# The high part of the attention probabilities as a packed tile in six of eight steps

## What was changed

Eight steps form a pattern. In steps 2, 3 and 6 ScalarE takes the exponential twice, once into a packed bfloat16 tile and once into the float32 tile. In steps 0, 4 and 7 VectorE casts the float32 tile into the packed one. In steps 1 and 5 the high part stays the upper half of the float32 word. The ring of eight float32 tiles becomes a ring of three for the six steps with a packed tile, and two tiles for the other two. The low part is a plain difference, without the factor 0.99725.

```diff
@@ -17,7 +17,6 @@
 DC = D // 128
 SHIFT = 6.0
 HEADROOM = 64.0
-PSCALE = 1.0 - 0.00275
 KB = 1024
 
 NCH = NTOK // 512
@@ -31,6 +30,34 @@
 LB = 4
 PRING = 8
 NPC = 64
+
+
+def phi_by_act(i):
+    return i % 8 in (2, 3, 6)
+
+
+def phi_by_dve(i):
+    return i % 8 in (0, 4, 7)
+
+
+def phi_is_upper(i):
+    return i % 8 in (1, 5)
+
+
+def count(pick, i):
+    full, rest = divmod(i + 1, 8)
+    return full * sum(pick(j) for j in range(8)) + sum(pick(j) for j in range(rest))
+
+
+def has_phi(i):
+    return not phi_is_upper(i)
+
+
+def phi_slot(i):
+    return count(has_phi, i % 8) - 1
+
+
+SHARED = [i for i in range(NS) if has_phi(i)]
 
 
 def chunk_tiles(c):
@@ -196,9 +223,10 @@
         qh = [sb(f"qh{i}", 8 + 32 * i, [128, NQ], BF) for i in range(2)]
         ql = [sb(f"ql{i}", 12 + 32 * i, [128, NQ], BF) for i in range(2)]
         vh = [sb(f"vh{i}", 16 + 32 * i, [128, 32, 128], BF) for i in range(2)]
-        pat = (24, 28, 56, 196, 128, 132, 136, 140)
-        p32 = [sb(f"p32{i}", o, [128, 1024], F32) for i, o in enumerate(pat)]
-        pup = [b[:].bitcast(BF).rearrange("p (n two) -> p n two", two=2) for b in p32]
+        pring = [sb(f"pring{i}", o, [128, 1024], F32) for i, o in enumerate((24, 28, 56))]
+        pwide = [sb(f"pwide{i}", o, [128, 1024], F32) for i, o in enumerate((196, 128))]
+        pupper = [b[:].bitcast(BF).rearrange("p (n two) -> p n two", two=2) for b in pwide]
+        phi = [sb(f"phi{i}", 132 + 2 * i, [128, 1024], BF) for i in range(6)]
         ysa = sb("ysa", 60, [128, 512], F32)
         ysb = sb("ysb", 62, [128, 512], F32)
         plo = [sb(f"plo{i}", 144 + 2 * i, [128, 1024], BF) for i in range(PRING)]
@@ -286,6 +314,8 @@
         s_hd = [sem(f"s_hd{i}") for i in range(2)]
         s_vd = [sem(f"s_vd{i}") for i in range(2)]
         s_S = sem("s_S")
+        s_phE = sem("s_phE")
+        s_phC = sem("s_phC")
         s_p32 = sem("s_p32")
         s_plo = sem("s_plo")
         s_BC = sem("s_BC")
@@ -355,6 +385,12 @@
 
         def kp_of(i):
             return i % NKP
+
+        def p_full(i):
+            return pwide[i % 8 // 4][:] if phi_is_upper(i) else pring[(count(has_phi, i) - 1) % 3][:]
+
+        def p_high(i):
+            return pupper[i % 8 // 4][:, :, 1] if phi_is_upper(i) else phi[phi_slot(i)][:]
 
         blk = g.enter_context(nc.Block("all"))
 
@@ -431,7 +467,12 @@
 
             def pv_hi(i):
                 h, kp, n = head_of(i), kp_of(i), i // NKP
-                tensor.wait_ge(s_p32, i + 1)
+                if phi_by_act(i):
+                    tensor.wait_ge(s_phE, count(phi_by_act, i))
+                elif phi_by_dve(i):
+                    tensor.wait_ge(s_phC, count(phi_by_dve, i))
+                else:
+                    tensor.wait_ge(s_p32, i + 1)
                 if i % SPH == 0:
                     tensor.wait_ge(s_vd[h % 2], 16 * (h // 2 + 1))
                 a, b = acc[2 * n % 3], acc[(2 * n + 1) % 3]
@@ -441,7 +482,7 @@
                     elif n >= 2:
                         tensor.wait_ge(s_ab, n - 1)
                     for j in range(2):
-                        tensor.matmul(a, vh[h % 2][:, kp + 16 * j], pup[i % PRING][:, j * 512:(j + 1) * 512, 1],
+                        tensor.matmul(a, vh[h % 2][:, kp + 16 * j], p_high(i)[:, j * 512:(j + 1) * 512],
                                       start=(j == 0), stop=False)
                     return
                 if kp == 1:
@@ -453,7 +494,7 @@
                     for half, dst in enumerate((a, b)):
                         rows = slice(64 * half, 64 * half + 64)
                         op = tensor.matmul(dst, vh[h % 2][rows, kp + 16 * j],
-                                           pup[i % PRING][rows, j * 512:(j + 1) * 512, 1],
+                                           p_high(i)[rows, j * 512:(j + 1) * 512],
                                            start=(kp == 1 and j == 0 and half == 1),
                                            stop=(kp == NKP - 1 and j == 1),
                                            tile_position=(64 * half, 0))
@@ -482,7 +523,7 @@
                     kp = kp_of(i)
                     for j in range(2):
                         js = slice(j * 512, (j + 1) * 512)
-                        for part, src in enumerate((pup[i % PRING][:, js, 1], plo[i % PRING][:, js])):
+                        for part, src in enumerate((p_high(i)[:, js], plo[i % PRING][:, js])):
                             q = 32 * (2 * j + part)
                             op = tensor.matmul(ps_c[q:q + 32, :], ones32[:], src,
                                                start=(kp == 0), stop=(kp == NKP - 1),
@@ -663,10 +704,19 @@
                 if i == 0:
                     scalar.wait_ge(s_nsh, 1)
                 scalar.wait_ge(s_S, i + 1)
-                if i >= PRING:
-                    scalar.wait_ge(s_BC, (i - PRING) // G + 1)
-                scalar.activation(out=p32[i % PRING][:], in_=ps_s[i % 2][:], func=AF.Exp,
-                                  scale=0.125, bias=nsh[:, h // 2:h // 2 + 1]).then_inc(s_p32, 1)
+                shift = nsh[:, h // 2:h // 2 + 1]
+                if phi_by_act(i):
+                    if i >= PRING:
+                        scalar.wait_ge(s_BC, (i - PRING) // G + 1)
+                    scalar.activation(out=p_high(i), in_=ps_s[i % 2][:], func=AF.Exp,
+                                      scale=0.125, bias=shift).then_inc(s_phE, 1)
+                if phi_is_upper(i):
+                    if i >= PRING:
+                        scalar.wait_ge(s_BC, (i - PRING) // G + 1)
+                elif count(has_phi, i) > 3:
+                    scalar.wait_ge(s_plo, SHARED[count(has_phi, i) - 4] + 1)
+                scalar.activation(out=p_full(i), in_=ps_s[i % 2][:], func=AF.Exp,
+                                  scale=0.125, bias=shift).then_inc(s_p32, 1)
 
             def evac_a(n):
                 scalar.wait_ge(s_A, n + 1)
@@ -953,11 +1003,23 @@
                     if r == 12:
                         ln_lo(c + 1, 1)
 
+            def cast_hi(i):
+                vector.wait_ge(s_p32, i + 1)
+                if i >= PRING:
+                    vector.wait_ge(s_BC, (i - PRING) // G + 1)
+                vector.tensor_copy(p_high(i), p_full(i)).then_inc(s_phC, 1)
+
             def split_lo(i):
-                vector.wait_ge(s_p32, i + 1)
-                vector.scalar_tensor_tensor(out=plo[i % PRING][:], in0=p32[i % PRING][:], scalar=PSCALE,
-                                            in1=pup[i % PRING][:, :, 1],
-                                            op0=ALU.mult, op1=ALU.subtract).then_inc(s_plo, 1)
+                if phi_by_dve(i):
+                    vector.wait_ge(s_phC, count(phi_by_dve, i))
+                else:
+                    vector.wait_ge(s_p32, i + 1)
+                    if phi_by_act(i):
+                        vector.wait_ge(s_phE, count(phi_by_act, i))
+                    if i >= PRING:
+                        vector.wait_ge(s_BC, (i - PRING) // G + 1)
+                vector.tensor_tensor(out=plo[i % PRING][:], in0=p_full(i), in1=p_high(i),
+                                     op=ALU.subtract).then_inc(s_plo, 1)
 
             def evac_sums(n):
                 vector.wait_ge(s_BC, (n + 1) * NKP // G)
@@ -1006,6 +1068,8 @@
                                             in1=ah[:, hs], op0=ALU.add, op1=ALU.subtract).then_inc(s_al, 1)
 
             for i in range(NS):
+                if phi_by_dve(i):
+                    cast_hi(i)
                 split_lo(i)
                 if i >= NKP:
                     if i % NKP == 4:
```

## What the kernel has to compute

```python
xn = layernorm(x)                          # x: (4, 4096, 1024) float32
attn = softmax(q @ k.T * 64**-0.5)         # 16 heads of 64
x = x + proj(attn @ v) + ffn(xn)           # ffn: two of eight experts, gelu, mean
```

## Baseline

| what | value |
|---|---|
| median of 3 runs | 3920.44 us (3384.35 to 4003.57) |
| profiled execution, its time | 3384.44 us |
| profiled execution, span of its slowest core | 3382.9 us |
| granted TensorE clock, all cores | 0.996 to 0.998 |
| PE busy, whole span | 3321.7 us (98%) |
| DVE busy, whole span | 1785.9 us (53%) |
| ACT busy, whole span | 1502.7 us (44%) |
| busy in 1000 to 1100 us: PE, DVE, ACT | 99.21, 79.94, 72.07 us |
| busy in 1300 to 1400 us: PE, DVE, ACT | 98.56, 82.88, 73.13 us |
| busy in 1800 to 1900 us: PE, DVE, ACT | 99.14, 78.03, 71.00 us |

### One profiled run, no edit

One profiled execution on the slowest core, in us unless ns is written; L12 is line 12 of the kernel. 1 busy time (PEld: TensorE's weight loads), 2 busy tenths in 40 slices (PEclk: granted clock), 3 DMA queues, 4 the chain that ended last, 5 costly groups with the idle time before them and its releaser, 6 DMA issues.

```text
span 3382.9 us, 64782 instructions; the slowest of 8 cores (3378.9 to 3382.9 us)
## 1 busy us (share of the span) xinstructions
PE 3321.7 (98%) x25868; PEld 1424.5 (42%) x26088; DVE 1785.9 (53%) x1809; ACT 1502.7 (44%) x1552; POOL 163.6 (5%) x141
## 2 busy tenths in 40 slices
PE   7899999999999999999999999999999999999999
PEld 3344444444444443444444444444444444444444
DVE  6442342443477878878787887877882111000000
ACT  2221221221477777777777777777773222000000
POOL 1221231110000000000000000000000000000000
PEclk9999999999999999999999999999999999999999
DMA  8466376652610212202122021210202653431311
GB/s 240 113 194 190 118 208 167 170 181 84 200 38 4 56 49 52 52 2 65 39 53 52 3 64 39 53 52 4 63 27 70 205 174 125 156 112 32 112 32 32
DMA packets 135765, 311.18 MB, mean 92 GB/s; under 512 B 24984, under 2 KB 74136, under 8 KB 122416
## 3 DMA queue, kind: packets, MB, share of 16 engines
q1 hardware_dynamic: 130736, 290.22, 29.6%
q0 software_dynamic: 4736, 16.80, 1.9%
HBM read 201.43 MB, written 105.54 MB: 91 GB/s over the span
## 4 chain that ended last, share of the span: by engine, by line
PE 97%; issue 1%; DMA 1%; DVE 0%; ACT 0%; another core or an unknown queue 0%; SPq 0%; DVEq 0%; ACTq 0%
PE ps_s L427 21%; PE ps_a L455 9%; PE ps_c L487 7%; PE ps_a L477 5%; PE ps_x L455 4%; PE ps_s L400 3%; PE ps_s L401 3%; PE ps_s L402 3%; PE ps_x L477 2%; PE ps_s L397 2%; PE ps_s L396 2%; PE ps_s L398 2%; PE ps_s L514 2%; PE ps_s L535 2%; PE ps_s L537 2%; PE ps_s L515 2%
## 5 line engine op out<-in xcount | busy, mean ns | idle before, releaser
L958 DVE SCALAR_TENSOR_TENSOR plo<-p 128x1024 bf16<-128x1024 f32 x1024 | 1202.7, 1219 | 319.1 <-ACT p L668 317.3
L668 ACT ACTIVATE p<-ps_s,nsh 128x1024 f32<-128x1024 f32 x1024 | 1132.6, 1115 | 415.2 <-PE ps_s L427 406.5
L455 PE MATMUL ps_a<-p,vh 64*128 64x512 bf16 x2580 | 588.9, 384 | 0.0
L427 PE MATMUL ps_s<-qh,kh 64*128 64x512 bf16 x2048 | 397.8, 379 | 4.2 <-ACT p L668 3.5
L427 PE MATMUL ps_s<-qh,kl 64*128 64x512 bf16 x2048 | 396.5, 376 | 0.0
L427 PE MATMUL ps_s<-ql,kh 64*128 64x512 bf16 x2048 | 395.9, 375 | 0.0
L455 PE MATMUL ps_x<-p,vh 64*128 64x512 bf16 x1260 | 384.1, 384 | 0.0
L487 PE MATMUL ps_c<-p,ones 128*32 128x512 bf16 x2048 | 282.6, 395 | 1.0 <-issue 1.0
L487 PE MATMUL ps_c<-plo,ones 128*32 128x512 bf16 x2048 | 265.1, 379 | 0.0
L427 PEld LDWEIGHTS ps_s<-qh,kh 64*128 64x128 bf16 x2048 | 112.9, 92 | 324.9 <-issue 291.6
L455 PEld LDWEIGHTS ps_a<-p,vh 64*128 64x128 bf16 x2580 | 186.9, 94 | 144.5 <-issue 0.9
(11 more groups left out here) (252 smaller groups left out, 4700.7 us busy)
## 6 DMA issues: line engine op xcount, KB each, us to landing
xn<-xN SPq DMA_DIRECT2D x32, 512.0 KB, 10.2
xt<-xT SPq DMA_DIRECT2D x16, 1024.0 KB, 14.3
V_s<-vt SPq DMA_DIRECT2D x16, 1024.0 KB, 5.2
vh<-V_s SPq DMA_DIRECT2D x16, 1024.0 KB, 11.8
wst<-wblk SPq DMA_DIRECT2D x24, 512.0 KB, 8.3
WH_s<-eoh SPq DMA_DIRECT2D x40, 256.0 KB, 4.3
WL_s<-eol SPq DMA_DIRECT2D x40, 256.0 KB, 5.1
KH_s<-ehi SPq DMA_DIRECT2D x64, 128.0 KB, 5.5
```

The source lines that it names most:

```text
L427: op = tensor.matmul(ps_s[i % 2][:, j * 512:(j + 1) * 512], k_[h % 2][rows, ks], q_[h % 2][rows, qs], start=(t == 0), stop=(t == 2), tile_ ...
L455: op = tensor.matmul(dst, vh[h % 2][rows, kp + 16 * j], pup[i % PRING][rows, j * 512:(j + 1) * 512, 1], start=(kp == 1 and j == 0 and half ...
L668: scalar.activation(out=p32[i % PRING][:], in_=ps_s[i % 2][:], func=AF.Exp, scale=0.125, bias=nsh[:, h // 2:h // 2 + 1]).then_inc(s_p32, 1)
L958: vector.scalar_tensor_tensor(out=plo[i % PRING][:], in0=p32[i % PRING][:], scalar=PSCALE, in1=pup[i % PRING][:, :, 1], op0=ALU.mult, op1= ...
```

## Forecast, written ahead of the run

The prediction took TensorE to bound the attention stage, with ScalarE and VectorE drawing level after the change. A 34 us gain from packed reads, against some 35 us of new waits, gave 3386 us beside 3384 us, range 3345 to 3450 us.

## Measured

Run time went up by 1.6%.

The changed kernel is slower: 1.0158 times the kernel before, 95% interval [1.0129, 1.0188]. Its profiled execution took 3437.47 us, against 3384.44 us before, so 53 us were added. (The medians over all executions, 3512.26 us for the changed kernel and 3652.89 us for the one before, also hold executions in which a die ran at a lower granted clock; the ratio leaves these out.) In the profiled execution the granted clock is 0.996 to 0.999 on all cores, where it was 0.996 to 0.998.

A forecast was written before the change was run, and what follows sets the result against it.

The forecast's parts named there:

- TensorE sets the time and the packed read saves 34 us: Attention stage: TensorE limits; reading the high part packed saves 0.27 us in eight steps, 128 times, 34 us.
- The exponential costs 1.11 us and the split keeps its time: ScalarE: three added exponentials in eight steps at 1.11 us, 9.3 to 12.7 us; VectorE's two-source split stays at 1.22 us.
- The cast costs 0.80 us: VectorE: three added casts in eight steps at 0.80 us each, priced as one-source float operations, 10.4 to 12.8 us.
- the strongest other side: Cast at the split's 1.2 us: VectorE limits at 14.1 us per eight steps, about 3530 us; no separate chance given.
- The three engines stand level at 12.7 to 12.8 us in eight steps, and waits of 0.3 us take the gain back: TensorE and ScalarE at 12.7 us, VectorE 12.8 us; new waits on ScalarE, 0.1 to 0.6 us, cost some 35 us.
- The remark that the waits would come above all where a block is evacuated: New waits on ScalarE were expected above all in steps that also evacuate a block, within the 0.1 to 0.6 us.
- Time: Whole kernel: 3386 us beside 3384 us; chances: faster by over 2% 0.05, within 2% 0.79, slower by over 2% 0.16.

## Afterwards

### Why the prediction was wrong

**The main cause.** The slowdown is TensorE waiting for the added work of both helper engines, mostly where that work meets the drains. In the first half of each block of 16 steps, ScalarE and VectorE have besides their part in the steps the drains of the block before: the accumulator (0.61 us) and its fold (0.63 us) on ScalarE, the sums (0.68 us) and the join (0.68 us) on VectorE. TensorE, which works in order, waits for them within the same steps. The added exponentials and casts used up the slack that had covered this. In the changed kernel the drain of the accumulator stands behind four exponentials, and TensorE's value product waits for it: the median distance between the starts of two score passes there went from 1.11 to 1.94 us, 64 times 53 us. In the other half of a block, with the same casts and exponentials but, of the drains, only a last addition of 0.68 us on VectorE, the medians show no such wait: steps 8 to 15 take 12.77 us where they took 12.90 us. With both the casts and the second exponentials cut to 64 of 1024 columns, the kernel took 3370 us in place of 3437 us.

The rest of the loss sits in few blocks. A pair of heads is eight blocks, and once in that time VectorE also normalizes and splits the pair's output. In the third block of a pair the changed kernel took 28.70 us, in the last three 26.47 us; before, these were 25.98 and about 25.9 us. When only the casts were cut to 64 columns the third block took 27.07 us, and when only the second exponentials were, 28.75 us, so these are mostly the casts' waits. Mean less median of a block grew by 0.32 us, 64 times some 20 us.

The account by the distances: four long ones shorter by 0.07 us, minus 18 us; the wait at step 4, plus 53 us; the few blocks, plus 20 us; together 55 us, against 53 us measured. (The wait at step 4 is counted for all 64 blocks. Seven of them, each the third of a pair of heads, do not have it but lose more at other steps, and the term of the few blocks is what is left over.)

**Step by step.**

- *TensorE sets the time and the packed read saves 34 us.* The term was mis-sized, by more than half: with the added work nearly taken away the kernel came out 15 us below the one before (the interval of that ratio just includes 1), and with the stride put back into the changed kernel it lost 13 us. A slot on the packed operand is indeed shorter, by about what was forecast for one. But of the four pairs of value slots in four steps one reads the upper half anyway, which the forecast took into account, and two are followed by scores that wait for the exponential of two steps before. In the kernel before, in steps 2 and 3 of four (counted from 0), the scores start 0.14 us after that exponential ends in over 98% of the cases; in steps 0 and 1 it has ended over 1.8 us earlier. So the distances ahead of those scores, 1.13 and 1.10 us, do not shrink with the operand: with the stride gone and the added work cut to 64 columns they are still 1.13 and 1.10 us. Only the last pair and the sums can shorten anything. The prediction named this wait and didn't apply it to its own gain.
- *The exponential costs 1.11 us and the split keeps its time.* Right by the recorded times, 1.12 us and 1.22 us. Of ScalarE's queue an added exponential takes a little less: those that follow each other without a wait start 1.00 us apart.
- *The cast costs 0.80 us.* Right for what the cast takes of VectorE's time, though it is recorded with 0.69 us: the split of the same tile, which waits for it, starts 0.79 us after the cast does.

```profile
1820.33 1.22 DVE L1021 TENSOR_TENSOR plo<-pring,phi 128x1024 bf16<-128x1024 f32 x1
1821.46 0.69 DVE L1010 CAST phi<-pring 128x1024 bf16<-128x1024 f32 x1
1822.25 1.23 DVE L1021 TENSOR_TENSOR plo<-pring,phi 128x1024 bf16<-128x1024 f32 x1
```

The Trainium skill ("VectorE: DVE Perf Modes", section "Mode 2×_2P") says that an operation with one source and its destination in SBUF streams two results a cycle even in float32, which one with two tensor sources can't; the trace agrees, 0.69 us for the cast beside 1.22 us for the split of the same 1024 columns. So the strongest other side, a cast at 1.2 us and VectorE as the limit at 3530 us, did not come.

- *The three engines stand level at 12.7 to 12.8 us in eight steps, and waits of 0.3 us take the gain back.* This is the step that failed. The waits, booked with some 35 us (0.3 us in eight steps is 38 us), are worth 3437.5 - 3369.9 = 68 us, 0.53 us in eight steps: within the 0.1 to 0.6 us that were allowed for, but not the likeliest value, and together with a gain of 15 us in place of 34 us enough to turn no change into 1.6% slower. They were expected on ScalarE, but VectorE has its share: with the second exponentials cut and the casts kept, the kernel still took 50 us more than with both cut. The level itself came out near the sums: in eight steps of 13.4 us ScalarE is busy for 12.3 us and VectorE for 12.6 us. But averages over the stage hid that the load is uneven: one half of a block kept pace with TensorE and the other did not. The remark that the waits would come above all where a block is evacuated was right; no price was worked out for it from the order of the operations there.
- *Time.* 3386 us, an end unmoved, was forecast. 3437 us is inside the range of 3345 to 3450 us and within the 2% that was held likeliest, but the kernel did move: 1.3% to 1.9% slower by the interval. That the added work would cost more than the packed read gives was not the forecast.

**What stays open.** The runs show that neither one engine nor one misplaced drain is the whole cause. Moving one second exponential away from the drain of the accumulator removed that wait to the last hundredth and brought the kernel only from 3437 to 3426 us, as others took its place. A kernel without the drains was not run; that they are what sets the two halves of a block apart rests on the named waits and on the comparison of the halves. Whether some order of the operations within a block has none of these waits was not tried.

### What to carry to other kernels

Price added work on a helper engine in the part of the loop where that engine is fullest, not by its busy share of the stage: 92% and 94% busy was no trouble in one half of most blocks and cost 0.83 us a block in the other. If the engine on the critical path has two helpers in parallel, relieve both in an experiment before judging either: relieving VectorE alone gave 12 us, ScalarE alone 17 us, both together 68 us. And before booking a faster operation on the critical engine, look whether the next one starts when it ends, or when something else is ready.

### What the runs showed of the hardware

TensorE's matmuls with a bfloat16 moving operand at a stride of four bytes are slower than with a packed one, though by little. From the groups of TensorE in the kernel after, 1000 to 2500 us:

```profile
L496 PE MATMUL ps_a<-phi,vh 64*128 64x512 bf16 x1624 | 366.6, 376 | 3.0 <-DVE phi L1010 2.6
...
L528 PE MATMUL ps_c<-phi,ones 128*32 128x512 bf16 x1342 | 220.4, 378 | 0.0
...
L496 PE MATMUL ps_a<-pwide,vh 64*128 64x512 bf16 x590 | 137.0, 385 | 22.2 <-ACT ysa L725 22.1
...
L528 PE MATMUL ps_c<-pwide,ones 128*32 128x512 bf16 x448 | 90.0, 396 | 0.0
```

`phi` is packed, `pwide` strided: 376 beside 385 ns for 64 rows, 378 beside 396 ns for 128 rows of operand against ones. With the stride put back on the packed tiles, and nothing else changed, the kernel took 3450 us in place of 3437 us. The Trainium skill ("SBUF — State Buffer", section "Door 1: The DMA port swizzle") says that accesses run at full rate as long as at least two fall into one 16-byte line, by which a stride of two bfloat16 elements would be free. The measurement differs: the distance between score passes that holds the low parts and the sums is 3.11 us with the stride and 3.04 us without. It decides.

ScalarE's exponentials that follow each other without a wait start 1.00 us apart, though each is recorded with 1.11 us (1825.15 and 1826.15 us in the timeline of the result). VectorE's splits overlap too: of 1.22 us each, they start 1.14 us apart.
